# The start of an attention kernel, worked through by halves of the tokens

### What does this kernel compute?

```python
mod = (_silu(c) @ wmod).reshape(8, 6, 1, -1)       # sa, ca, ga, sb, cb, gb
h = _layernorm(x) * (1 + ca) + sa
c_q, c_kv = h @ W_dq, h @ W_dkv                    # 256 -> 64
Q, K, V = c_q @ W_uq, c_kv @ W_uk, c_kv @ W_uv     # 64 -> 16 heads x 16
scores = where(causal, Q @ K.T / sqrt(16), -inf)
x = x + ga * (softmax(scores) @ V) @ W_o
h = _layernorm(x) * (1 + cb) + sb
x = x + gb * ((h @ W1.T + b1) @ W2.T + b2)
```

### Which lines change?

All of it lies ahead of the first attention slot. LN1, the down and the first up projections of batch 0 run half by half (512 tokens each). The first four heads' parts of half 0 are stored and loaded before those of half 1 are stored. `wmod` is loaded in two parts, the first (two chunks of six) ahead of the second half of x, the other behind the projection weights; TensorE waits for each weight where it is used, and no longer for `W_o`. In the max pass of batch 0's first group the causal mask is added by a matmul into PSUM, so that VectorE takes a plain maximum there.

```diff
-    PROLOGUE = LN1_T + DOWN + UPS[0] + V[:-1] + UPS[1] + [("max_t", 0)]
+    PROLOGUE = ([task for i in range(QH) for task in LN1_T[i * KD:(i + 1) * KD] + [DOWN[i]] + UPS[0][2 * i:2 * i + 2]]
+                + V[:-1] + UPS[1] + [("max_t", 0)])
...
             sp.dma_start(xa[:, 0:QB, :], x_v[:, 0:QB]).then_inc(s["x_half_loaded"], 16)
+            wmod_v = wmod.rearrange("(k p) n -> p k n", p=P)
+            sp.dma_start(wmod_s[:, :, 0:2 * D], wmod_v[:, :, 0:2 * D]).then_inc(s["loaded_wmod_first"], 16)
             sp.dma_start(xa[:, QB:T, :], x_v[:, QB:T]).then_inc(s["x_loaded"], 16)
-            sp.dma_start(wmod_s, wmod.rearrange("(k p) n -> p k n", p=P)).then_inc(s["loaded_wmod"], 16)
...
             sp.dma_start(wuv[DC:2 * DC, :], W_uv).then_inc(s["loaded_w"], 16)
+            sp.dma_start(wmod_s[:, :, 2 * D:6 * D], wmod_v[:, :, 2 * D:6 * D]).then_inc(s["loaded_wmod"], 16)
...
-            store_first(0)
-            store_first(1)
-            load_first(0)
+            for i in HALVES:
+                store_first(i)
+                load_first(i)
             store_second_rows()
-            load_first(1)
             load_stacks(0, 1)
...
-            rstd_of(0, 0)
+            for i in HALVES:
+                tiles = slice(i * QB, (i + 1) * QB)
+                pool.wait_ge(first_var[i], 1)
+                nc.gpsimd.tensor_tensor(rstd[:, 0, tiles], var[:, 0, tiles], half[:, tiles], ALU.pow).then_inc(first_rstd[i], 1)
...
-            for at in NORM_SLOTS[0]:
-                normalised(0, 0, at)
             for task in PROLOGUE:
+                if task in (LN1_T[0], DOWN[0]):
+                    first_slot = 0 if task == LN1_T[0] else QB // 2
+                    for at in NORM_SLOTS[0][first_slot:first_slot + QB // 2]:
+                        normalised(0, 0, at)
                 task_out(prologue, 0, task, 0)
...
             def maximum(b, g, n):
                 qb, h0, nh, k0, w, diagonal = max_tiles[n]
                 dve.wait_ge(s["max_scores"], b * G * NMAX + g * NMAX + n + 1)
+                diagonal = diagonal and (b > 0 or g > 0)
...
-            pe.wait_ge(s["loaded_wmod"], 16)
+            pe.wait_ge(s["loaded_wmod_first"], 16)
...
-            pe.wait_ge(s["loaded_w"], 16 * 9)
...
+                    masked = diagonal and b == 0 and g == 0
+                    if masked:
+                        mm(bank[:, (j + 1) * w - P:(j + 1) * w], ident_b[:], mask_qk[:, NQ - P:NQ], start=True, stop=False,
+                           skip_group_check=True)
                     last = mm(bank[:, j * w:(j + 1) * w], qs[0:ROWS, h, qb * P:(qb + 1) * P],
-                              ks[0:ROWS, h, k0:k0 + w], start=True, stop=True)
+                              ks[0:ROWS, h, k0:k0 + w], start=not masked, stop=True, skip_group_check=masked)
```

More of the change, by code:

```diff
@@ L305, in build @@
         u = ps("u", [P, NQ])
-        names = ("loaded_w loaded_c loaded_wmod zeroed pool_const dve_const c_exped silu_step silued gate_mm "
+        names = ("loaded_w loaded_wo loaded_wd loaded_wmod_first loaded_c loaded_wmod zeroed pool_const dve_const c_exped silu_step silued gate_mm "
                  "gate_step gate_floor mods_mm mods_done gates_stored "
@@ L327, in build @@
         half_step = [sem(f"last_step{i}") for i in HALVES]
+        first_step, first_var, first_rstd = ([sem(f"first_{n}{i}") for i in HALVES] for n in ("step", "var", "rstd"))
         normed = sem("last_normed")
@@ L411, in _ @@
             for k in range(KD):
-                sp.dma_start(wd[:, k, 0:DC], W_dq[k * P:(k + 1) * P, :]).then_inc(s["loaded_w"], 16)
-                sp.dma_start(wd[:, k, DC:2 * DC], W_dkv[k * P:(k + 1) * P, :]).then_inc(s["loaded_w"], 16)
+                sp.dma_start(wd[:, k, 0:DC], W_dq[k * P:(k + 1) * P, :]).then_inc(s["loaded_wd"], 16)
+                sp.dma_start(wd[:, k, DC:2 * DC], W_dkv[k * P:(k + 1) * P, :]).then_inc(s["loaded_wd"], 16)
             sp.dma_start(wuq[0:DC, :], W_uq).then_inc(s["loaded_w"], 16)
@@ L416, in _ @@
             sp.dma_start(wuv[DC:2 * DC, :], W_uv).then_inc(s["loaded_w"], 16)
+            sp.dma_start(wmod_s[:, :, 2 * D:6 * D], wmod_v[:, :, 2 * D:6 * D]).then_inc(s["loaded_wmod"], 16)
             for k in range(KD):
-                sp.dma_start(wo[:, k, :], W_o[k * P:(k + 1) * P, :]).then_inc(s["loaded_w"], 16)
+                sp.dma_start(wo[:, k, :], W_o[k * P:(k + 1) * P, :]).then_inc(s["loaded_wo"], 16)
             def at_batch(view, b, n):
@@ L752, in iteration @@
                     add_bias(b - 1)
-            rstd_of(0, 0)
+            for i in HALVES:
+                tiles = slice(i * QB, (i + 1) * QB)
+                pool.wait_ge(first_var[i], 1)
+                nc.gpsimd.tensor_tensor(rstd[:, 0, tiles], var[:, 0, tiles], half[:, tiles], ALU.pow).then_inc(first_rstd[i], 1)
+                pool.wait_ge(first_rstd[i], 1)
+                nc.gpsimd.tensor_tensor(shift[:, 0, tiles], neg_mean[:, 0, tiles], rstd[:, 0, tiles], ALU.mult)\
+                  .then_inc(first_rstd[i], 1)
+            pool.sem_inc(ln_rstd[0], 2)
             pool.wait_ge(s["split_step"], 4 * 3 + 6)
@@ L819, in normalised @@
                 i = NORM_SLOTS[n].index(at)
-                act.wait_ge(ln_rstd[n], batch * 2 + 2)
+                if n == 0 and batch == 0:
+                    act.wait_ge(first_rstd[i // (QB // 2)], 2)
+                else:
+                    act.wait_ge(ln_rstd[n], batch * 2 + 2)
                 if n == 0 and batch > 1:
@@ L981, in ln1 @@
                 if at in (2, 3, 4, 5):
-                    if at == 2 and a == 0:
-                        dve.wait_ge(s["x_half_loaded"], 16)
-                    elif at == (4 if a == 0 else 2):
+                    if at == 2:
                         dve.wait_ge(s["x_loaded"], a * 16 + 16)
@@ L1006, in normalise_end, with moments_half @@
                   .then_inc(normed_end, 1)
-            def moments_half(i):
+            def moments_half(i, n, upto, step, done):
                 tiles = slice(i * QB, (i + 1) * QB)
[L1011 to L1014, removed]
+                mean_e, m2_e, mean_o, m2_o = (stats[:, n, tiles, e] for e in (1, 2, 4, 5))
+                mean_, dif_, var_ = neg_mean[:, n, tiles], dif[:, n, tiles], var[:, n, tiles]
+                dve.wait_ge(stat_step[n], upto)
                 nc.vector.tensor_tensor(mean_, mean_e, mean_o, ALU.add).then_inc(step, 1)
@@ L1024, in moments_half @@
                 nc.vector.scalar_tensor_tensor(out=var_, in0=var_, scalar=1.0 / D, in1=dif_, op0=ALU.mult,
-                                               op1=ALU.add).then_inc(half_var[i], 1)
+                                               op1=ALU.add).then_inc(done, 1)
             def normalised_half(i):
@@ L1048, in last_work @@
                         statistics(1, B - 1, x1_last, range(2 * j, 2 * j + 2))
-                    moments_half(i)
+                    moments_half(i, 1, (B - 1) * (T + 6) + (i + 1) * QB, half_step[i], half_var[i])
                     if i == 0:
@@ L1066, in post_work @@
                     dve.wait_ge(s["gate_loaded"], p * 16 + 16)
-                    dve.wait_ge(s["loaded_w"], 16 * 9)
+                    dve.wait_ge(s["loaded_wo"], 16 * KD)
                     for k in range(KD):
@@ L1142, in iteration @@
                         invert_piece((30, 42, 43).index(slot))
-            for at in range(2, 11):
-                if at == 10:
+            dve.sem_inc(stat_step[0], 6)
+            for i in HALVES:
+                dve.wait_ge(s[("x_half_loaded", "x_loaded")[i]], 16)
+                statistics(0, 0, xa, range(i * QB, (i + 1) * QB))
+                moments_half(i, 0, 6 + (i + 1) * QB, first_step[i], first_var[i])
+                if i == 0:
                     modulation(0, sm[:, 2, :])
-                ln1(0, at)
+                    dve.wait_ge(s["mods_done"], 2)
+                    nc.vector.tensor_copy(mod1_b[:], batch_entry(mods[:, :, 0:4], 0)).then_inc(s["mod1_picked"], 1)
+            dve.sem_inc(ln_var[0], 1)
             split(dve, nc.vector, 0, prologue, 0)
@@ L1225, in task_in @@
                 elif name == "down":
+                    if phase is prologue and i == 0:
+                        pe.wait_ge(s["loaded_wd"], 16 * 2 * KD)
                     for k in range(KD):
@@ L1229, in task_in @@
                     _, t, w, _ = task
+                    if phase is prologue and task == UPS[0][0]:
+                        pe.wait_ge(s["loaded_w"], 16 * 3)
                     last = mm(sc_, (wuq, wuk)[w][:, t * P:(t + 1) * P], cqT[:, i * NQ:(i + 1) * NQ],
@@ L1281, in max_tile @@
             def max_tile(b, g, n):
-                qb, h0, nh, k0, w, _ = max_tiles[n]
+                qb, h0, nh, k0, w, diagonal = max_tiles[n]
                 if b == 0 and g == 0:
@@ L1361, in _ @@
                 if task == UPS[1][0]:
+                    pe.wait_ge(s["loaded_wmod"], 16)
                     modulation(sm[:, 0, :], (3, 4))
```

### What does the profiler show before the change?

The page is one execution under the profiler, slowest core; times in us unless marked ns, Lnnn a source line. Parts: engine busy times, 40 slices in busy tenths (PEclk is TensorE's granted clock), DMA queues, the critical chain, the costliest instruction groups (busy, mean ns, idle before and its releaser), DMA issues.

```text
span 1393.3 us, 25005 instructions
## 1 busy us (share of the span) xinstructions
PE 1306.3 (94%) x8744; PEld 639.0 (46%) x8744; DVE 1016.9 (73%) x3176; ACT 821.0 (59%) x1226; POOL 322.5 (23%) x307
## 2 busy tenths in 40 slices
PE   5679989999999999999999999999999999999996
PEld 4124335443554445544454435544355444544455
DVE  3777767876877778777787767787778777878724
ACT  4127756667547576566666665475755667645660
POOL 1300520126001360016301251013600145010202
PEclk9679989999999999999999999999999999999999
DMA  4770386508662195614665077631866238550141
GB/s 107 171 122 32 86 154 132 120 2 152 148 150 71 51 165 126 141 40 99 141 150 103 29 135 165 130 93 41 158 142 123 59 77 146 122 117 32 18 125 43
DMA packets 100220, 146.80 MB, mean 105 GB/s; under 512 B 18051, under 2 KB 55619, under 8 KB 100095
## 3 DMA queue, kind: packets, MB, share of 16 engines
q1 hardware_dynamic: 100095, 145.20, 49.1%
HBM read 101.26 MB, written 34.62 MB: 98 GB/s over the span
## 4 chain that ended last, share of the span: by engine, by line
PE 70%; DVE 15%; ACT 5%; issue 4%; DMA 2%; SPq 2%; POOL 1%; ACTq 0%; DVEq 0%; POOLq 0%
PE u L1332 16%; PE sm L1299 15%; PE st L1316 13%; DVE sm L949 5%; PE sm L1230 4%; PE sm L1272 4%; PE sm L1251 4%; PE sm L1277 4%; PE st L1314 3%; DVE mx L953 3%; PE sm L1227 2%; PE sm L1223 2%; PE sm L1234 2%; ACT prob L847 1%; ACT xn L824 1%
## 5 line engine op out<-in xcount | busy, mean ns | idle before, releaser
L847 ACT ACTIVATE prob<-st 128x1024 f32<-128x1024 f32 (+3 forms) x768 | 584.8, 811 | 324.1 <-PE st L1316 321.0
L949 DVE CUSTOM_DVE_ANT_0 sm<-sm,mask_qk 128x128 f32<-128x128 f32 (+3 forms) x1024 | 480.7, 513 | 166.8 <-PE sm L1299 162.9
L1299 PE MATMUL sm<-ks,qs 96*128 96x512 bf16 (+3 forms) x1536 | 451.6, 337 | 27.4 <-DVE mx L949 10.4
L1316 PE MATMUL st<-qs,ks 99*128 99x512 bf16 (+3 forms) x1536 | 408.5, 329 | 1.8 <-ACT prob L847 1.1
L953 DVE TENSOR_REDUCE mx<-sm 128x1 f32<-128x512 f32 x512 | 333.2, 685 | 56.9 <-PE sm L1299 54.5
L1332 PE MATMUL u<-prob,vs 128*32 128x512 f32 (+3 forms) x3072 | 328.7, 501 | 8.7 <-ACT us L835 8.3
L1299 PEld LDWEIGHTS sm<-ks,qs 96*128 96x128 bf16 x1536 | 139.7, 98 | 296.1 <-issue 80.0
L1314 PE MATMUL st<-mask_kq,ident_b 128*128 128x128 bf16 x1024 | 205.7, 221 | 17.1 <-DMA qs<-mrow 12.1
L1316 PEld LDWEIGHTS st<-qs,ks 99*128 99x128 bf16 x1536 | 148.5, 99 | 120.9 <-ACT prob L847 20.2
L688 POOL TENSOR_TENSOR rstd<-var,half 128x8 f32<-128x8 f32 x15 | 24.6, 1642 | 591.7 <-DVE var L934 591.7
L949 DVE DVE_READ_ACCUMULATOR2_ANT mx<- 128x1 f32 x1024 | 142.6, 139 | 0.0
(11 more groups left out here) (139 smaller groups left out, 998.7 us busy)
## 6 DMA issues: line engine op xcount, KB each, us to landing
qs<-parts_scratch SPq DMA_DIRECT2D x186, 128.0 KB, 4.7
ks<-parts_scratch SPq DMA_DIRECT2D x186, 128.0 KB, 7.3
parts_scratch<-parts SPq DMA_DIRECT2D x30, 768.0 KB, 5.9
w<-L_ffn_W_dram SPq DMA_DIRECT2D x16, 1024.0 KB, 5.4
uc<-us SPq DMA_DIRECT2D x124, 64.0 KB, 2.4
xa<-L_attn_x_dram SPq DMA_DIRECT2D x7, 1024.0 KB, 5.7
w<-L_attn_x_dram SPq DMA_DIRECT2D x7, 1024.0 KB, 6.2
w<-inv_scratch SPq DMA_DIRECT2D x14, 512.0 KB
```

Of the source, the lines that this page charges most:

```text
L847: nc.scalar.activation(prob[:, n % 2, 2 * pair:2 * pair + 2, q0:NQ], st[:, pair, :, q0:NQ], ACT.Exp, scale=SCALE).then_inc(s["exped"], 1)
L949: last = nc.vector.tensor_tensor_reduce(out=scores, in0=scores, in1=mask_qk[:, NQ - w:NQ], scale=1.0, scalar=LOWEST, op0=ALU.add, op1=ALU. ...
L1299: last = mm(bank[:, j * w:(j + 1) * w], qs[0:ROWS, h, qb * P:(qb + 1) * P], ks[0:ROWS, h, k0:k0 + w], start=True, stop=True)
L1316: last = mm(st[:, pair, j, q0:NQ], ks[:, h, kb * P:(kb + 1) * P], qs[:, h, qh * NQ + q0:(qh + 1) * NQ], start=not diagonal, stop=True, ski ...
```

### How long did it take before?

| | |
|---|---|
| time, median of 3 | 1393.76 us (1392.14 to 1395.7) |
| the profiled execution: its own time / its span | 1394.97 us / 1393.3 us |
| busy, share of span: PE, DVE, ACT, POOL | 94%, 73%, 59%, 23% |
| first attention score after the row maxima landed | 84.8 us after the start |

### Faster or slower?

The kernel needs nearly the same time, 0.27% more.

The changed kernel takes 1397.25 us (median of 9; 1394.89 to 1400.05), where the kernel before, timed beside it, takes 1394.56 us (median of 9). The ratio is 1.0027, 95% interval [1.0016, 1.0037]: slower by about a quarter of a per cent. The profiled execution spans 1395.5 us, 2.2 us more than the 1393.3 us of before. Executions that ran slow as a whole (two of those behind the experiments, 1439.78 and 2151.23 us) are left out of the ratios and of the readings.

A forecast was written before the change was run, and what follows sets the result against it. The landing of the first row maxima (84.8 us), set by SyncE's queue and the DMA engines, was taken as the bound. At best about 3 us off, 1 to 3 left: 1393.8 less about 2 gives 1391.8 us, range 1387 to 1395.5.

The forecast's parts named there:

- the max pass would be early: Before first attention: half 1's loads land some 8 to 10 us earlier, plain maxima take off another 1 or 2 us.
- 2.2 us of slack: SyncE's queue was free for the row maxima 2.2 us before VectorE had them; counted within at best about 3 us gained.
- 1 us of less crowded landing: DMA landings at the start: less crowding takes off 1 us, counted within at best about 3 us gained.
- the shift of the queue: SyncE's queue hardly moves: the second rows' store begins at 43 to 45 us, where it began at 42.9.
- Half 0's split: Front of batch 0: split ready at about 25 us, where its store began at 31.4 before.
- A store and its landing: SyncE's queue: about 3.6 us, standing twice, each followed by 12 load issues of 5.6 to 6.5 us together.
- strongest way to the other side: Second rows' store and everything behind slip 3 us or more, clock rises later: about 1397 us; slower given 0.08.
- forecast of 1 to 3 us gained at the start: First row maxima land behind the third stack on DMA engines 0.94 busy, which leaves 1 to 3 us gained.

The follow-up runs named there:

- another execution of the same start: Changed kernel with batch 0's fourth-group row maxima issued ahead of the next batch's second-stack loads and parts store: 1395.18 us, ratio 1.0011.
- the kernel before with the same late edit: Kernel before, with batch 0's fourth-group row maxima issued ahead of the next batch's second-stack loads and parts store: 1394.62 us, ratio 1.0003.
- two other traces of the changed start: Changed kernel with next batches' first-group maxima on ScalarE's queue (1418.27 us), and with batch 0's fourth-group maxima issued ahead of the next second-stack loads (1395.18 us).
- the other pair of traces: Changed kernel and kernel before, both with batch 0's fourth-group maxima issued ahead of the next batch's second-stack loads: 1395.18 and 1394.62 us.

### Why was the prediction wrong?

The prediction was 1391.8 us with a range of 1387 to 1395.5 us, within 0.3% as the likeliest. 1397.25 us lies above the range. The change is within 0.3% but on the side that was not forecast.

What held. The forecast said that the max pass would be early and that this would be worth little, since SyncE's one queue and the DMA engines behind it, and not TensorE or VectorE, decide when the first row maxima land. It was so, and it is the main cause of the measured outcome: VectorE had the maxima at 69.94 us instead of 77.65, and TensorE then waited 11.6 us for them to land instead of 3.0. The change does the early part sooner, but it puts the store of the second rows (heads 4 to 7) behind a second full round of store, landing and 12 load issues, so that store begins at 46.03 us instead of 42.92. Everything hangs on it (ScalarE's second up projections, GpSimd's splits, the loads of the third stack, heads 8 to 11, at 70.92 instead of 69.98 us), and the row maxima stand behind those loads. Attention began at 85.80 us instead of 84.82. Storing the second rows ahead of the second round of loads, with nothing else altered, began it at 77.87 us and brought the time to 1390.08 us, 0.9968 of the kernel before, where the change as made had 1.0027. Issuing the row maxima ahead of the third stack, again alone, began it at 73.58 us, with 1389.24 us (0.9963). So the queue's order is shown to be what kept the change from gaining.

What failed is two terms of the forecast's sum, which took 2.2 us of slack and 1 us of less crowded landing as gained and hardly any shift of the queue as lost.

The first is the shift of the queue. The forecast had the store of the second rows at 43 to 45 us; it began at 46.03 us, 3.1 us later than before. Two pieces of it were too small:

- Half 0's split was put at about 25 us; its store began at 27.23 us. The first half's down and up projections ran slow on TensorE: the down projection took 3.79 us and the two ups 2.09 + 1.91 us, where the second half's took 1.96, 1.10 and 1.02 us for the same work. In another execution of the same start the first half's ups took 1.12 and 1.02 us; there the store began at 25.79 us and that of the second rows at 45.15 us, 1.4 us later than in its partner, the kernel before with the same late edit (43.77 us).
- A store and its landing were put at 3.6 us; they were 31.07 - 27.23 = 3.84 and 40.47 - 36.61 = 3.86 us. Together with 12 issues of 5.5 us each this gives 27.23 + 2 x 9.4 = 46.0 us, the measured start, 1 us past the upper end of the forecast.

Behind the second rows the less crowded landings gave back 2.2 of the 3.1 us, more than the 1 us forecast: the last of the second rows' two stores landed 5.1 us after its issue instead of 6.1, and the last store of the parts that the third stack reads 3.6 us instead of 4.8. So the third stack's loads began 0.94 us late.

The second is the slack. Before, the queue was free for the row maxima 2.2 us ahead of VectorE, and the forecast counted these 2.2 us as gained. They were worth nothing: the maxima were issued 1.2 us sooner than before (76.44 instead of 77.65 us) and landed 1.0 us later, because they land when the 1.5 MB ahead of them have come in. Measured from the first of the third stack's loads the landing came after 84.77 - 69.98 = 14.79 us before and 85.75 - 70.92 = 14.83 us after. In six other traces with the maxima behind that stack it came after 13.2 to 14.6 us. Where the maxima were issued 5.5 us behind its first load, they landed after 13.4 to 14.8 us, and where 7.4 to 7.7 us behind it, after 13.2 to 14.8 us. The forecast had said in words that the maxima land behind the third stack; had it been consistent, it would have carried over the start of the third stack alone.

The forecast's strongest way to the other side was second rows 3 us late with everything behind them, a clock that rises later, and about 1397 us. Its second rows came true, and so did its number, but only 0.9 of the 3.1 us reached the third stack and 1.0 us the start. That the time is 1397.25 us is thus in part luck for that rival. It was given 8%, as slower by over 0.3%, which did not come: the time is 0.27% up.

Of the clock the two first traces show a little: from the first score to the first copied output the lag grew from 1.0 to 1.4 us, and from 90 to 100 us the granted clock was 0.90 where it was 0.99. That the longer idle time did it is not shown: in two other traces of the changed start, with first scores at 85.32 and 83.51 us, the same window has 1.00.

What stays open is why the time is longer at all. The times differ by 2.7 us in the medians, and by 2.2 to 5.2 us by the interval of the ratio. The start explains 1.0 us in one pair of traces, 1.4 us by the first copied output. It is not a fixed amount: in the other pair of traces of the same two starts the changed kernel's first score came 1.3 us sooner than the other's (83.51 against 84.82 us), and by the first copied output they were level (100.8 and 100.9 us). That pair's times were still 0.0008 apart in ratio, which is within the noise. So the forecast of 1 to 3 us gained at the start came true in that pair and missed in the first, and in neither did the time show a gain.

A further part may lie near 190 us, in TensorE's wait for the fourth group's maxima of batch 0. In five traces with the changed front (the halved work on the other engines and the new order of the weights' loads), among them those with the other orders of the queue, it was 6.7 to 9.6 us; in the two with the old front 5.5 and 5.7 us, one of them with the new order of the queue. In these single executions the difference goes with the front and not with the queue's order, and no run shows its cause. With the transfer of these maxima moved ahead, in both kernels, another wait of 5.1 and 4.2 us took its place.

Nor did shifts of the start pass one to one into the time. With the new order alone in the kernel before, attention began 5.1 us later and the time rose by 0.15% only ([0.9999, 1.0032]). With the old order put back in the changed kernel, attention began at 83.08 us, and the time was 1395.29 us (1.0014, [1.0, 1.0028]). The gains of 8 to 12 us did pass for the greater part. Both gainful orders together were not tried.

### What carries over to other kernels?

Where one engine issues all DMAs in written order, work out that queue as its own critical path: its issue times, each landing that it waits for, and what stands behind. Storing and loading a stage half by half, as here, doubles the landings that this queue stands through and delays the long chain that needs both halves; the short chain that was sped up then waits for it. A small transfer that the next stage needs belongs ahead of large loads that are needed later; look then at what the large loads were holding in place, here the next batch's x and b1.

### What did the runs show of the hardware that was not expected?

TensorE's matmuls of the first half ran at down to half their speed while the granted clock was recorded as full. The clock and TensorE's matmuls of the down projection (512 columns; four records for each half, x8 are both) in the changed kernel, as windows (PE busy, ..., PEclk, DMA share, GB/s) and as durations (min/median/max ns):

```profile
16.00:20.00 4.00, 3.31 (x5) 0.93 (x4) 0.00 (x0) 2.67 (x5) 0.02 (x1) 1.00 0.10 34
```

```profile
L1247 PE MATMUL st<-hT,wd x8: 592/864/1220, 15.3 to 27.6; 128*128 128x512 f32 x8
```

In the kernel before the same matmuls took 592 ns in the median and 921 ns at most from 21.2 us on. The slow ones lie where TensorE had only short pieces of work between waits (3.31 of 4 us busy, 0.93 us of weight loads). Here a clock of 1.00 in the record went with matmuls at half speed, so in these first 20 us the durations say more than the record. What slowed them was not tested.

Each 8 KB transfer of row maxima took 1.9 us when issued ahead of the third stack and 8.0 to 8.8 us behind its 1.5 MB. The rate at which such 1.5 MB came in differed between executions, 131 GB/s from 74 to 80 us in the changed kernel's trace and 148 GB/s in another trace of the same start. And single executions of one and the same kernel on one chip ranged over 11 us (1388.58 to 1399.51 us in 31 runs), four times the difference that was to be explained.
